# Second pass of a slot mixture: half of the softmax sum moved from VectorE to GpSimd

**Profile.** One profiled execution on the slowest core, in us unless ns is written; L12 is line 12 of the kernel. 1 busy time (PEld: TensorE's weight loads), 2 busy tenths in 40 slices (PEclk: granted clock), 3 DMA queues, 4 the chain that ended last, 5 costly groups with the idle time before them and its releaser, 6 DMA issues. The chain is left out here.

```text
span 4398.5 us, 71293 instructions
## 1 busy us (share of the span) xinstructions
PE 3972.4 (90%) x24296; PEld 2392.6 (54%) x24408; DVE 3135.4 (71%) x4729; ACT 2277.7 (52%) x3560; POOL 1962.4 (45%) x1490
## 2 busy tenths in 40 slices
PE   4888888867997899999999999999997999899999
PEld 1544444545896433333333333333334888789998
DVE  4666666644222588777877878777877999889998
ACT  1555445556664555555555555555554333345554
POOL 1000000025600655555555555555421999844444
PEclk8999999998998899999999999999998999999999
DMA  3222222241322000000000000000002000000000
GB/s 75 32 31 31 31 31 31 31 157 49 120 77 78 10 5 5 5 5 5 5 5 6 6 6 6 6 6 5 1 1 67 0 0 0 10 16 8 8 8 9
DMA packets 87889, 108.77 MB, mean 25 GB/s; under 512 B 14577, under 2 KB 59633, under 8 KB 87153
## 3 DMA queue, kind: packets, MB, share of 16 engines
q1 hardware_dynamic: 79426, 88.34, 8.7%
q0 software_dynamic: 8192, 16.79, 1.3%
HBM read 41.13 MB, written 37.75 MB: 18 GB/s over the span
## 5 line engine op out<-in xcount | busy, mean ns | idle before, releaser
L1761 ACT ACTIVATE c_probs<-c_ps_scores,c_shift,c_key_scale 128x512 f32<-128x512 f32 x1024 | 741.1, 774 | 660.3 <-PE c_ps_scores L1821 660.3
L449 DVE TENSOR_REDUCE a_neg_max<-a_ps_max 128x1 f32<-128x384 f32 (+3 forms) x704 | 428.9, 638 | 264.3 <-PE a_ps_max L580 259.7
L1575 POOL TENSOR_TENSOR c_square<-c_raw 128x512 f32<-128x512 f32 x238 | 268.5, 1128 | 763.9 <-ACT c_raw L1778 763.9
L1821 PE MATMUL c_ps_scores<-c_queries,c_keys 64*128 64x512 f32 x2048 | 582.4, 645 | 15.2 <-issue 15.2
L1582 POOL TENSOR_TENSOR c_inverse<-c_norm,c_power 128x8 f32<-128x8 f32 x256 | 555.1, 2168 | 13.3 <-DVE c_norm L1670 7.2
L1835 PE MATMUL c_ps_out<-c_probs,c_v 128*64 128x512 f32 x2048 | 553.1, 618 | 1.2 <-DVE c_outT L1710 1.1
L1704 DVE RECIPROCAL c_rsum<-c_ps_sum 128x512 f32<-128x512 f32 x128 | 429.7, 3357 | 135.7 <-PE c_ps_sum L1845 135.1
L1821 PEld LDWEIGHTS c_ps_scores<-c_queries,c_keys 64*128 64x128 f32 x2048 | 154.6, 185 | 371.6 <-ACT c_probs L1761 207.2
L511 ACT ACTIVATE a_probs<-a_ps_st 128x768 f32<-128x768 f32 x256 | 207.5, 811 | 285.0 <-PE a_ps_st L593 285.0
L578 PE MATMUL a_ps_max<-a_heads_k,a_heads_q 128*128 128x128 bf16 (+3 forms) x992 | 272.6, 313 | 68.0 <-DVE a_neg_max L449 35.4
L2424 POOL TENSOR_TENSOR d_weights<-d_expd,d_total 128x2048 f32<-128x2048 f32 x64 | 231.9, 3624 | 179.9 <-DVE d_total L2460 179.9
(11 more groups left out here) (284 smaller groups left out, 8606.2 us busy)
## 6 DMA issues: line engine op xcount, KB each, us to landing
a_heads_q<-a_parts_q SPq DMA_DIRECT2D x192, 64.0 KB
a_heads_k<-a_parts_k SPq DMA_DIRECT2D x192, 64.0 KB
b_sorted_rows<-b_nothing SPq DMA_DIRECT2D x46, 256.0 KB, 3.1
b_w_in<-b_sorted_rows SPq DMA_DIRECT2D x46, 256.0 KB, 2.9
routed_given<-b_w_in SPq DMA_DIRECT2D x46, 256.0 KB, 2.0
out_dram<-x_rows SPq DMA_DIRECT2D x64, 64.0 KB, 1.5
b_w_in<-in_w_W SPq DMA_DIRECT2D x1, 2048.0 KB, 10.1
b_w<-in_w_W SPq DMA_DIRECT2D x8, 256.0 KB
```

The lines of the kernel that those rows point to most:

```text
L449: nc.vector.tensor_reduce(neg_max[:, qt, h:h + k], ps_max[:, u % 2, 0:k * cols].rearrange("p (h c) -> p h c", c=cols), AX.X, ALU.max, nega ...
L1575: nc.gpsimd.tensor_tensor(square[i % 2][:, :], raw[i % RAWS][:, :], raw[i % RAWS][:, :], ALU.mult).then_inc(square_ready, 1)
L1761: nc.scalar.activation(probs[pair % 2][:, kt, odd, :], ps_scores[:, 2 * half + odd, :], ACT.Exp, bias=shift[:, h:h + 1], scale=key_scale[p ...
L1821: last = mm(ps_scores[:, 2 * half + odd, :], keys[par][own, pair, kt * P:(kt + 1) * P], queries[par][own, pair, :], start=True, stop=True)
```

**Old kernel.**

| what | number |
|---|---|
| median of 3 executions | 4401.15 us (4397.65 to 4401.3) |
| profiled execution | 4400.27 us, span 4398.5 us |
| busy over the span | PE 90%, DVE 71%, ACT 52%, POOL 45% |
| 4100 to 4200 us, in the second pass | PE busy 99.62 us, DVE 92.52, ACT 53.06, POOL 49.18, PE clock 1.00 |
| VectorE's wait for logits in the second pass (L2436) | 24.4 us in 58 waits |

**Computes.**

```python
def _L1_ffn_ref(x, phi_w, phi_b, expert_w, expert_b):
    logits = (jnp.einsum('tzd,ed->tze', x, phi_w) + phi_b).reshape(t, z, n, p)   # n = 64 experts, p = 32 slots
    D = jax.nn.softmax(logits, axis=3)
    C = jax.nn.softmax(logits, axis=2)
    X_tilde = jnp.einsum('tznp,tzd->npd', D, x)
    ...
    Y_tilde = jnp.einsum('npd,ndH->npH', X_tilde, expert_w) + expert_b[:, None, :]
    Y = jnp.einsum('tznp,npH->tzH', C, Y_tilde)
    return Y
x = x + _L1_ffn_ref(_layernorm(x, axis=-1), ...)
```

**Patch.** GpSimd gets a step of its own in each tile: once both halves have their exponentials, it adds the 32 x 32 numbers of the second half to those of the first, into a new buffer `folded`. VectorE waits for that buffer in the place of the exponentials, and its sum reads 1024 numbers per row where it read 2048. The multiplication follows as before.

```diff
+            folded = sb("d_folded2", [P, SLOTS, SEXPERTS // 2])
...
                         if there(n + 2 if isinstance(n, int) else n):
                             rows_rest(pool, rest, n + 2, par)
                         if there(n):
+                            pool.wait_ge(exp_done, 2 * (n + 1))
+                            above_zero(pool, total_ready, n)
+                            nc.gpsimd.tensor_tensor(folded[:, :, :], half_of(expd[par], 0), half_of(expd[par], 1), ALU.add)\
+                                .then_inc(folds_made, 1)
                             pool.wait_ge(inverse_ready, n + 1)
-                            pool.wait_ge(exp_done, 2 * (n + 1))
...
                     def invert(n, par):
-                        dve.wait_ge(exp_done, 2 * (n + 1))
+                        dve.wait_ge(folds_made, n + 1)
 
                         above_zero(dve, weights_ready, n)
-                        nc.vector.tensor_reduce(total[:, 0, :], expd[par][:, :].rearrange("p (s e) -> p s e", e=SEXPERTS),
-                                                AX.X, ALU.add).then_inc(total_ready, 1)
+                        nc.vector.tensor_reduce(total[:, 0, :], folded[:, :, :], AX.X, ALU.add).then_inc(total_ready, 1)
```

More of the change, by code:

```diff
@@ L2383, in stage_slots @@
                 sem(f"d2_{n}") for n in ("total_ready", "inverse_ready", "weights_ready", "turned", "weightsT_ready", "mixed", "added"))
-            stored, half_peak_ready = sem("d2_stored"), sem("d2_half_peak_ready")
+            stored, half_peak_ready, folds_made = sem("d2_stored"), sem("d2_half_peak_ready"), sem("d2_folds_made")
             placed = sem("d2_placed")
```

**After the run.** Run time went up by 2.1%.

The changed kernel takes 4493.11 us (median of 4 executions, 4489.76 to 4494.41); the kernel before takes 4400.88 us (4397.65 to 4401.3) beside it. The ratio is 1.0209, 95% interval 1.0197 to 1.0221: 92.2 us slower.

The account below looks back on a forecast made before the run. The prediction took a loop through GpSimd's fold and VectorE's in-order list to bound each second-pass tile: 4.3, 2.2, 0.1, 1.2 and 1.8 or 2.0 us, together 9.7 against 8.29, about 92 us over 64 tiles: 4493 us, 4466 to 4520.

Parts of the forecast that it names:

- The loop: Second pass, shift to next shift through GpSimd's low rows and fold, then VectorE's sum, inverse and peak: 9.7 us against 8.29.
- from the shift to the fold: Second pass, from the start of VectorE's shift until GpSimd is through with the low rows: 4.3 us.
- the fold: GpSimd's adding of the two halves in each second-pass tile: 2.2 us, taken from a range of 1.9 to 2.6.
- the hand-over to VectorE: Second pass, from the end of GpSimd's fold to the start of VectorE's sum: about 0.1 us.
- the sum: VectorE's shortened sum over 1024 elements in each second-pass tile: about 1.2 us, where 2048 took 2.27.
- from there to the next shift: Second pass, from the end of VectorE's sum to its next shift: 1.8 us, 2.0 in the other kind of tile.
- GpSimd's multiplication: Second pass, after the inverse: it has room before the next low rows, so it adds nothing.
- The fall-back case: Second pass: fold hidden, TensorE alone sets the tile at 8.15 us, about 4392 us; any faster result had chance 0.03.

**Why the prediction was right, and where its terms were off.**

**The main cause.** The change made the kernel 92.2 us slower (4400.88 to 4493.11 us) because VectorE, which runs its list in order, now waits in each tile for GpSimd's fold, 2.45 us in the tile at 4157 us and 154.3 us in all; the peak behind the sum starts only at 4158.54, although its logits were done at 4155.54. With the fold made by GpSimd in the same place and read by nobody, the kernel took 4400.87 us, as before, so the added work itself costs nothing. With the sum shortened and no fold to wait for, it took 4385.42 us, so the wait costs the 92 us and also the 16 us that the shorter sum brings by itself. With the fold moved ahead of another GpSimd operation, so that it started 0.74 us sooner, the kernel took 4448.79 us, which is 44 us less, about 0.7 us for each of 64 tiles.

**The loop was named rightly, and its length was nearly right.** The prediction followed one tile from shift to shift: exponentials, fetch, low rows on GpSimd, fold, sum, inverse, peak, next shift, 9.7 us against 8.29. The changed kernel's trace gives 9.64 and 9.93 us, 9.78 on average. By terms: from the shift to the fold 4.26 us (predicted 4.3); the fold 2.37 us (2.2); the hand-over to VectorE 0.03 us (0.1); the sum 1.22 us (1.2); from there to the next shift 1.75 or 2.05 us (1.8 or 2.0). The first of these sums is 4.26 + 2.38 + 0.03 + 1.22 + 1.75 = 9.64.

**Two terms were mis-sized, and the exact total is luck.** The fold was priced between a 1024-element multiplication (1.92 us) and twice a 512-element fold (2.58 us), and the value taken, 2.2 us, was 0.17 short; the hand-over to VectorE, for which no row was named, was 0.07 too long by the profile. The sum came to 9.7 us, 0.08 short of the 9.78 measured, which would be 5 us over 64 tiles. It was luck that the total still met the measurement, 4493 us against 4493.11. The steady step grew by 1.50 us, which times 64 is 96, but the first and last steps of the second pass grew by less (0.06 us in the first, 0.80 in the last but one). The prediction had no such term, and its short sum made up for it.

The 512-element fold would have been the better guide. From it to the 1024-element fold the cost grows by (2370 - 1284) / 512 = 2.12 ns for each element; between the multiplications of 1024 and 2048 elements it is (3622 - 1914) / 1024 = 1.67 ns. In the multiplication one operand is a short row of inverses, read over and over; no run shows whether that is the reason. The Trainium skill (GPSIMD Engine Reference, section 3.1, Elementwise — side-by-side cycle accounting) puts a two-input operation of GpSimd at about 2.6 cycles for an element and explains it by two reads that take turns at one port. At its 1.2 GHz that is 2.2 us for 1024 elements, as an estimate from that page. The trace comes near for two full operands, with 2.12 ns an element and 2.37 us for the whole, and the multiplication is cheaper than that.

**GpSimd's multiplication cost nothing, as predicted.** It starts after the inverse, at 4158.79, and ends at 4162.42; GpSimd then still waits 1.40 us for the next fetch, and TensorE's waits for it are 1.6 us from 3900 to 4480 us.

**The fall-back case was priced too high.** The prediction gave 4392 us to the case in which the fold hides and TensorE alone sets the tile, from the 8.15 us of the quicker of the two kinds of tile in the kernel before (the other takes 8.43), if the fold ended within some 0.7 us; it took 2.37. With the sum shortened on VectorE and nothing put on GpSimd the kernel took 4385.42 us and a tile 8.09 us, with TensorE busy for 100.00 of 100 us. So a tile could go below the 8.15 us. Still, with TensorE full, 1.06 us less work for VectorE in each tile (its sum takes 1.22 us for 2.28) brought only 16 us, where 64 times 1.06 would be 68.

**The rival that fell.** GpSimd's extra work could have slowed VectorE through the memory that they share. With the fold made and read by nobody, VectorE's sum over 2048 numbers ran beside it and took 2276 ns, as in the kernel before. The Trainium skill (SBUF — State Buffer, section SBUF: two separate sides) says that the shared port pair is taken by a VectorE operation in a two-port mode, or by one with two SBUF inputs against a GpSimd operation that reads SBUF. The sum has one tensor input, so the second of these does not apply to it, and the trace agrees in showing no delay. TensorE's clock was no part of it either: with TensorE busy for 85 of 100 us from 4100 us on, the granted clock was 1.00, the 2.4 GHz level, as in the kernel before.

**What to carry to other kernels.**

Handing part of an operation to an idle engine shortens the work of the busy one, but puts the helper's time and its queue into the chain of one iteration; add that chain up, from an operation of the busy engine to its next turn, before counting what is saved. If the helper's result is needed before the next operation in the busy engine's list, move other work between the request and its use, or move the request ahead in the helper's list, and then add up the other engines' lists again: here, with VectorE's second peak put ahead of the sum, 74 us were expected back and 38 came, as TensorE's order then held up the tile. And look first at what the next engine leaves: TensorE had room for about 0.2 us of the 1.06 saved in a tile.

**What was not expected.**

Taking the peak ahead of the folded sum removed VectorE's wait for the fold in all tiles but the last, and the kernel still took 4454.82 us where 4419 was expected. The tile went from 9.78 to 9.18 us and, by its timelines, stopped at a second loop, through the multiplication of 3.63 us, TensorE's turns and the logits behind them, then peak, sum and inverse; TensorE's wait for the multiplication rose from 1.6 us in one place to 49.8 us in 58.

GpSimd had room for 2.38 us more in each tile at no cost: with the fold made and read by nobody GpSimd was busy for 77.64 us from 4100 to 4200 us, and the kernel took as long as before.
